# Attention scores of the last head group over four PSUM banks in place of three

### What is the reference?

```python
# x: (4, 1024, 256)
xn = _layernorm(x)
x = x + _L0_attn_ref(xn, ...) + _L0_ffn_ref(xn, ...)
xn = _layernorm(x)
x = x + _L1_attn_ref(xn, ...) + _L1_ffn_ref(xn, ...)

def _L1_attn_ref(x, w_qkv, b_qkv, w_o, b_o):
    qkv = jnp.einsum('bsd,ed->bse', x, w_qkv) + b_qkv
    ...                                   # to (3, B, 16 heads, S, 16)
    scores = jnp.einsum('bhqd,bhkd->bhqk', q, k) / math.sqrt(HEAD_DIM)
    probs = jax.nn.softmax(scores, axis=-1)
    out = jnp.einsum('bhqk,bhkd->bhqd', probs, v)
    ...
    return jnp.einsum('bsd,ed->bse', out, w_o) + b_o
```

### Which lines change?

The last group's scores take bank 5 as their fourth.

For scores of the last head group (number 96 and on) the bank is no longer `n % 3`, but turns over 0, 1, 2 and 5. From the fifth score of the group on, score `n` waits for exponential `n - 4`; the fourth, the first to use bank 5, waits for the last reduction of the maxima; the first three wait as before. The exponentials read the same banks. Order and work of every engine are the same.

```diff
+FOUR_FROM = (NHG - 1) * STEPS * HG
+
+def score_bank(n):
+    return n % 3 if n < FOUR_FROM else (0, 1, 2, 5)[(n - FOUR_FROM) % 4]
...
             n = (hg * STEPS + s) * HG + j
-            wait(pe, exp_ok, n - 2)
-            pe.matmul(ps[:, n % 3, :], k_stack[hg][0:ROWS + PART, j, s * P:(s + 1) * P],
+            if n == FOUR_FROM + 3:
+                wait(pe, reduced, (NHG - 1) * HU - SECOND_AHEAD)
+            else:
+                wait(pe, exp_ok, n - (3 if n > FOUR_FROM + 3 else 2))
+            pe.matmul(ps[:, score_bank(n), :], k_stack[hg][0:ROWS + PART, j, s * P:(s + 1) * P],
                       q_stack[hg][0:ROWS + PART, j, :], start=True, stop=True).then_inc(scores_ps, 1)
...
-                act.activation(probs[:, s % 2, j, :], ps[:, (HG * t + j) % 3, :], ACT.Exp,
+                act.activation(probs[:, s % 2, j, :], ps[:, score_bank(HG * t + j), :], ACT.Exp,
                                scale=1.0 / HD ** 0.5).then_inc(exp_ok, 1)
```

### What did one profiled run look like?

One profiled execution on the slowest core, in us unless ns is written; L12 is line 12 of the kernel. 1 busy time (PEld: TensorE's weight loads), 2 busy tenths in 40 slices (PEclk: granted clock), 3 DMA queues, 4 the chain that ended last, 5 costly groups with the idle time before them and its releaser, 6 DMA issues.

```text
span 379.7 us, 5454 instructions; the slowest of 8 cores (376.2 to 379.7 us)
## 1 busy us (share of the span) xinstructions
PE 317.0 (83%) x1979; PEld 199.3 (52%) x1979; DVE 252.9 (67%) x400; ACT 188.1 (50%) x335; POOL 126.5 (33%) x128
## 2 busy tenths in 40 slices
PE   0078969796998997958994989989899999998975
PEld 0043735464776786856973867777523323322224
DVE  3567735889979599373579576777698888850004
ACT  2295742331344511437574424424477777787671
POOL 8400000038626453406975658646301001010000
PEclk9998988899699898996989899999999999999999
DMA  4976281059000000007059992000000000000001
GB/s 87 254 195 185 52 237 58 2 148 293 24 0 0 2 1 3 0 9 210 0 180 195 176 183 45 0 2 0 1 2 1 3 0 4 0 1 3 0 0 57
DMA packets 21608, 24.79 MB, mean 65 GB/s; under 512 B 3774, under 2 KB 18766, under 8 KB 21582
## 3 DMA queue, kind: packets, MB, share of 16 engines
q1 hardware_dynamic: 21582, 24.44, 26.5%
HBM read 20.41 MB, written 3.98 MB: 64 GB/s over the span
## 4 chain that ended last, share of the span: by engine, by line
PE 37%; DVE 7%; ACT 4%; POOL 4%; issue 2%; DMA 1%; ACTq 0%; DVEq 0%; POOLq 0%
PE ps L1432 8%; PE ps L1414 7%; PE ps L1422 5%; PE ps L1344 2%; PE ps L53 2%; PE ps L54 2%; PE ps L55 2%; POOL k_stack L1272 2%; PE ps L1389 2%; PE ps L1393 2%; PE ps L1391 2%; ACT parts L1608 2%; ACT parts L1624 1%; DVE half_max L1727 1%; DVE equal L1764 1%
## 5 line engine op out<-in xcount | busy, mean ns | idle before, releaser
L1608 ACT ACTIVATE parts<-ps 128x512 f32<-128x512 f32 x128 | 65.8, 600 | 23.2 <-PE ps L1414 23.2
L1817 DVE TENSOR_REDUCE half_max<-ps 128x1 f32<-128x512 f32 x90 | 56.0, 682 | 8.2 <-PE ps L1422 8.0
L433 PE MATMUL ps<-mask,table 128*32 128x464 bf16 (+2 forms) x432 | 30.7, 441 | 26.4 <-DVE mask L726 26.3
L1414 PE MATMUL ps<-q_stack,k_stack 99*128 99x512 bf16 x128 | 45.3, 382 | 4.6 <-ACT parts L1608 3.2
L388 POOL TENSOR_TENSOR stage<-stage 128x512 f32<-128x512 f32 x8 | 14.7, 1856 | 72.1 <-DVE stage L776 72.1
L433 PEld LDWEIGHTS ps<-mask,table 128*32 128x32 bf16 x432 | 11.9, 111 | 42.3 <-issue 24.8
L1432 PE MATMUL ps<-parts,v_sb 128*32 128x512 f32 x256 | 34.1, 605 | 0.1
L1727 DVE TENSOR_REDUCE half_max<-ps 128x1 f32<-128x512 f32 x38 | 26.1, 687 | 12.1 <-PE ps L1344 12.1
L1422 PE MATMUL ps<-k_stack,q_stack 96*128 96x512 bf16 x90 | 33.7, 380 | 0.4 <-DVE half_max L1817 0.4
L1414 PEld LDWEIGHTS ps<-q_stack,k_stack 99*128 99x128 bf16 x128 | 11.7, 97 | 39.2 <-ACT parts L1608 24.7
L53 PE MATMUL ps<-xt_hi,gu_hi 128*128 128x512 f32 (+2 forms) x56 | 27.8, 496 | 2.7 <-DVE qkv L1748 2.7
(11 more groups left out here) (239 smaller groups left out, 775.3 us busy)
## 6 DMA issues: line engine op xcount, KB each, us to landing
k_stack<-k_parts SPq DMA_DIRECT2D x24, 128.0 KB, 5.0
region<-idx_rows SPq DMA_DIRECT2D x2, 976.0 KB, 8.4
k_parts<-parts SPq DMA_DIRECT2D x4, 384.0 KB, 2.6
q_stack<-q_parts SPq DMA_DIRECT2D x24, 64.0 KB, 5.0
region<-in_gate_w SPq DMA_DIRECT2D x2, 704.0 KB, 8.9
region<-in_up_w SPq DMA_DIRECT2D x2, 704.0 KB, 7.1
dn<-in_down_w SPq DMA_DIRECT2D x1, 1408.0 KB, 9.4
x_sb<-in_x SPq DMA_DIRECT2D x2, 512.0 KB, 6.2
```

The source lines that it names most:

```text
L433: ins = pe.matmul(ps[j * QUARTER:(j + 1) * QUARTER, i % LOOK_BANKS, 0:cols], table[:, r, quad, :], mask[:, n % MASKS, j, 0:cols], start=(q ...
L1414: pe.matmul(ps[:, n % 3, :], k_stack[hg][0:ROWS + PART, j, s * P:(s + 1) * P], q_stack[hg][0:ROWS + PART, j, :], start=True, stop=True).th ...
L1608: act.activation(probs[:, s % 2, j, :], ps[:, (HG * t + j) % 3, :], ACT.Exp, scale=1.0 / HD ** 0.5).then_inc(exp_ok, 1)
L1817: dve.tensor_reduce(half_max[:, g % 2, u:u + 1], ps[:, max_bank(g, u), :], AX.X, ALU.max, negate=True).then_inc(reduced, 1)
```

### How fast was the old version?

| | |
|---|---|
| time, median of 3 runs | 382.79 us |
| lowest, highest | 380.59, 383.33 us |
| the profiled execution: its own time | 381.68 us |
| span of its slowest core (of 8) | 379.7 us |
| spans of the other cores | 376.2 to 379.4 us |
| busy: PE, DVE, ACT, POOL | 83%, 67%, 50%, 33% |
| granted clock of PE from 300 us on | 1.00 |

### What was expected?

In the last head group the fourth score's wait for its own step's first exponential was taken to delay TensorE's in-order work. Gains of 0.8, 1.3 and 0.7 us, some 2.8, took 382.8 to 380.0 us, range 377.9 to 382.2.

### Faster or slower?

Faster: a run takes 0.83% less time than it did.

| | before | after |
|---|---|---|
| time, median of 10 runs | 382.26 us | 378.85 us |
| lowest, highest | 380.59, 383.35 us | 377.29, 381.15 us |
| the profiled execution: its own time | 381.68 us | 377.83 us |
| span of its slowest core | 379.7 us (core 5) | 375.9 us (core 2) |

The ratio is 0.9917, with a 95% interval of 0.9888 to 0.9946: by the ratio 3.2 us of 382.26 less, between 2.1 and 4.3 (the medians differ by 3.4). In the profile after, L1425 is the score matmul, L1443 the weighted values, L1619 the exponential and L1626 the copy of a finished group's sums out of PSUM bank 6.

A forecast was written before the change was run, and what follows sets the result against it.

The forecast's parts named there:

- The first step of the group: Last head group's first step: weighted values start earlier without the wait, limited by the unmoved sums copy; about 0.8 us gained.
- Three further steps with gate and up work: Last head group: TensorE sets the pace while ScalarE idles, so three times 0.42 us, 1.3 us, is gained.
- The late steps: End of last group: exponentials take over at 2.06 us a step instead of 2.40; two pitches gain 0.34 each, 0.7 us.
- The way to the other side: Last group: denser TensorE work gets a lower clock, matmuls some 6 us longer, about 386 us; slower by over 1%: 0.03.

### Why was the prediction right, and which of its terms were off?

The main cause, first. In the kernel before, TensorE stood behind a full ring of three PSUM banks in every step of the last head group: the fourth score waited for the first exponential of its own step, and since TensorE takes its instructions in order, the weighted values and the gate and up matmuls behind it, which were ready, waited with it. A fourth bank takes that wait away. In a step with gate and up work the three scores ahead of it follow each other by 0.22 us, and the fourth came 0.64 us behind the third, so all behind it was 0.42 us late. The group fell from 23.07 to 19.97 us in the traces, 3.10 us, and the time from 382.26 to 378.85 us (ratio 0.9917, 0.9888 to 0.9946). With the fourth bank but the old waits the group took 23.15 us and the gain was gone, so it is the wait, not where the scores lie.

These are rows of the kernel before (L1414 scores, L1432 weighted values): the first scores of the last group, its fourth score, the third group's last weighted values behind it, and the first scores of the sixth step.

```profile
343.39 0.81 PE L1414 MATMUL ps<-q_stack,k_stack 99*128 99x512 bf16 x3 [0.54 <-DMA q_stack<-m_rows]
...
344.45 0.39 PE L1414 MATMUL ps<-q_stack,k_stack 99*128 99x512 bf16 x1 [0.26 <-ACT parts L1608]
...
344.77 1.06 PE L1432 MATMUL ps<-parts,v_sb 128*32 128x512 f32 x8
...
359.12 0.82 PE L1414 MATMUL ps<-q_stack,k_stack 99*128 99x512 bf16 x3
```

The prediction was 380.0 us, 0.7% less, by three terms that added up to 2.8 us. Term by term:

- **The first step of the group.** Its weighted values also need the copy of the third group's sums, and the prediction said that this copy would not move, so that the gain is 0.8 us and not more. The weighted values came 3.97 us behind the group's first score before and 3.02 after: 0.95 us. The step that failed is that the copy stays. Before, it started 2.51 us behind the first score, just after the third group's last weighted values had ended (344.77 + 1.06 = 345.83, copy at 345.90); those stood behind the fourth score too, and after the change they end 0.42 us earlier. The copy then starts 2.34 us behind the first score, right behind the four exponentials that stand ahead of it in ScalarE's order. With the fourth bank but the old waits it started 2.59 us behind, again just after those weighted values had ended (2.52): the copy goes with the wait.
- **Three further steps with gate and up work**, at 0.42 us each, 1.3 us. From the group's first weighted values to the first score of its sixth step it took 359.12 - 347.36 = 11.76 us before and 354.47 - 343.99 = 10.48 after: 1.28 us. TensorE set the pace on both sides, and all of the wait came back. Moving the fourth score behind the weighted values, with three banks, brought the stretch from the group's first score to the first of the sixth step down from 15.74 to 13.70 us (13.50 with four banks): here the place of the wait in TensorE's order is nearly the whole cost, 2.04 of 2.24 us.
- **The late steps**, 0.7 us, since without the wait TensorE would need about 2.0 us a step and the exponentials would take over with 2.06, in place of 2.40. From the first score of the sixth step to the last weighted values the trace shows 7.34 us before and 6.47 after: 0.87 us. ScalarE does hold these steps: with the weighted values of three of them halved, twelve exponentials took 5.99 us as against 6.00, and the end did not move. Mis-sized was its pace. The row of 2.06 us for four exponentials holds the end of the last, which overlaps the next when no gap follows; twelve in a row took 6.00 us, and the steps stood 1.97 us apart. The single exponential lasts 0.60 us, and (2.06 - 0.60) / 3 = 0.49 us is the distance from one to the next, so four in a steady stream take about 1.95. TensorE needed as much, 1.96 us from the sixth step's first score to the seventh's without a gap, so ScalarE did not overtake it but drew level. The Trainium skill, "ScalarE: Activation LUTs", section "What ACT_TABLE_LOAD costs", states that activations back to back overlap by about 93 ns; this trace comes near that, with 0.60 - 0.49 = 0.11 us.

In sum 0.95 + 1.28 + 0.87 = 3.10 us. Two terms were small, by 0.15 and 0.17 us, both on the cautious side, and the range of 377.9 to 382.2 us held the time. The time came out 1.15 us below the 380.0 forecast, and the two terms are only 0.3 us of that: 0.5 us is the start of the sum, 382.8 us from three runs where ten gave 382.26, and the rest lies within the interval of the measured gain (2.1 to 4.3 us).

- **The way to the other side**, to a time near 386 us, was a lower clock of TensorE under the denser work. It did not come: the granted clock from the first to the last score of the group was 1.00 after as before.
- **That a bank is needed, and not only another order**, the prediction left unsaid. It holds for the late steps alone, and for the one other order that was run. There three banks, with the fourth score behind the weighted values, took 7.62 us, and the fourth bank 6.47: a score put behind the weighted values has its exponential late, no gate and up work fills the time until then, and the wait of 0.26 us turns up in front of the third score of the next step.

The same gap of 0.26 us in step after step was the sign to read. The Trainium skill, "Perfetto Trace Analysis", section "Optimization Strategy", states that a gap that repeats over a stretch, on the engine that should be saturated, can mean too little SBUF or PSUM for the next tile. The trace bears that out: the gap goes with the fourth bank, and it came back, 0.26 us long, in a run that used three banks again from the sixth step on.

### What carries over to other kernels?

When a wait sits at the head of an in-order queue, count what stands behind it and is ready: the cost is the delay of all that in every step (here 0.42 us), not the idle time that the profile charges to the wait (0.26). A buffer that another stage has left takes it away at no work. Here a change of order did nearly as well in the steps where other ready work stood behind the moved score, and nothing in the steps where none did; there only the buffer helped. Size the pace of an engine that is about to take over by the distance between its instructions, not by the length of a row that ends with a gap.

### What did the runs show of the hardware that was not expected?

The tail behind the last weighted values takes two lengths, in both kernels: from the start of their last matmul to the end of the span 12.8 us on some cores and 14.3 to 14.5 on others, four long of eight before and five of eight after. In the single traces of the experiments it was four of eight with four banks and the old waits, one of eight with the weighted values halved, and none of eight with the fourth score moved or with three banks again from the sixth step on. Busy times and granted clock (PEclk, behind the counts) in stretches of the tail, of the kernel before, first of core 3, which has a long tail:

```profile
366.00:368.00 2.00, 0.93 (x9) 0.72 (x8) 1.54 (x3) 1.64 (x4) 0.00 (x0) 1.00 0.00 0
368.00:370.00 2.00, 2.00 (x10) 2.00 (x11) 1.03 (x2) 0.12 (x1) 0.00 (x0) 0.51 0.03 8
```

and of core 5, which has a short one:

```profile
370.00:372.00 2.00, 0.93 (x9) 0.72 (x7) 1.59 (x3) 1.64 (x4) 0.00 (x0) 1.00 0.00 0
372.00:374.00 2.00, 2.00 (x17) 2.00 (x18) 0.99 (x2) 0.07 (x1) 0.00 (x0) 1.00 0.03 8
```

Both cores run the same instructions; in the first stretch TensorE (the first busy time) is occupied for 0.93 of 2.00 us, waiting for ScalarE and VectorE. Then on core 3 the clock stands at 0.51, the lower level of 1.2 GHz, and ten matmuls fit where core 5 has seventeen. What decides between the two was not tested. It moves the end of a core by some 1.5 us, half of what the change gains. The two profiled spans are of a core with a short tail before and of one with a long tail after, so they don't give the gain by themselves.
